# Four graph layers on one core: no copies of single rows by SyncE, and near rows asked for four halves ahead

**Trace summary.** How to read it: one execution, slowest core, us unless ns; L and a number is a source line. 1 busy time by engine, 2 the same in 40 slices (tenths; PEclk the granted TensorE clock), 3 DMA queues, 4 the chain that set the end, 5 groups by cost and what they waited for, 6 DMA issues and landing times.

```text
span 13772.3 us, 49878 instructions
## 1 busy us (share of the span) xinstructions
PE 962.9 (7%) x3313; PEld 687.1 (5%) x3313; DVE 7205.8 (52%) x6973; ACT 5427.3 (39%) x6327; POOL 8519.6 (62%) x8602
## 2 busy tenths in 40 slices
PE   4122222220000000200000010000000000000001
PEld 3111111110000000100000010000000000000001
DVE  8644454446777775788888733433333222222222
ACT  5333333334555554566666523332322222222221
POOL 2466666667777776677777755665655555554554
PEclk7555555555555555555555555555555555555555
DMA  8645555545555554555555523333333222222222
GB/s 304 239 157 174 172 180 162 171 154 159 191 191 191 190 190 151 181 200 200 199 198 198 172 62 90 94 91 87 92 82 84 68 73 71 74 72 74 73 73 72
DMA packets 918375, 1946.12 MB, mean 141 GB/s; under 512 B 336921, under 2 KB 552693, under 8 KB 917620
## 3 DMA queue, kind: packets, MB, share of 16 engines
q1 hardware_dynamic: 586988, 1130.38, 23.7%
q0 software_dynamic: 330944, 812.65, 21.0%
q10 hardware_dynamic: 144, 0.41, 0.0%
HBM read 1203.79 MB, written 740.82 MB: 141 GB/s over the span
## 4 chain that ended last, share of the span: by engine, by line
issue 34%; SPq 26%; POOL 24%; ACT 4%; another core or an unknown queue 4%; DVE 4%; DMA 2%; PE 1%; POOLq 0%; ACTq 0%; DVEq 0%
POOL region L1419 23%; SPq L1745 21%; SPq L1749 3%; SPq L1712 1%; ACT psB L1621 1%; DMA region<-start_rows_by_src 1%; DVE region L692 1%; DVE region L693 1%; SPq L1721 0%; ACT work L1339 0%; ACT work L1608 0%; POOL start_rows_by_dst L1172 0%; PE psR L795 0%; ACT work L1684 0%
## 5 line engine op out<-in xcount | busy, mean ns | idle before, releaser
L1419 POOL DMA_INDIRECT region<-x,ix_s x1597 | 1510.5, 946 | 1410.8 <-DVEq L1511 906.1
L1608 ACT COPY work<-region 128x1664 f32<-128x1664 f32 (+1 forms) x496 | 1166.3, 2351 | 2959.8 <-issue 1320.0
L1419 POOL DMA_INDIRECT region<-h,ix_s x1597 | 1510.5, 946 | 1055.3 <-issue 541.3
L1590 DVE TENSOR_TENSOR_SCAN work<-work,psR 128x1792 f32<-128x1792 f32 (+2 forms) x496 | 1971.4, 3975 | 156.3 <-ACT work L1684 58.2
L1419 POOL DMA_INDIRECT region<-k,ix_s x1612 | 1524.8, 946 | 848.5 <-issue 534.8
L1419 POOL DMA_INDIRECT region<-kv,ix_s x1612 | 1711.5, 1062 | 518.8 <-issue 518.8
L1419 POOL DMA_INDIRECT region<-qm,ix_s x1612 | 1685.1, 1045 | 547.6 <-issue 547.6
L1490 DVE TENSOR_TENSOR_SCAN psB<-psB,work 128x1792 f32<-128x1792 f32 (+1 forms) x496 | 1485.2, 2994 | 401.1 <-ACT psB L1621 197.3
L1684 ACT COPY work<-work 128x1664 f32<-128x1664 f32 (+2 forms) x496 | 1537.3, 3099 | 0.0
L1575 DVE TENSOR_TENSOR psR<-region,psB 128x1664 f32<-128x1664 f32 x124 | 235.1, 1896 | 2084.7 <-ACT psR L1683 1282.1
L1683 ACT COPY psR<-work 128x128 f32<-128x128 f32 (+2 forms) x496 | 188.5, 380 | 2690.8 <-DMA state_p<-work 1934.5
(11 more groups left out here) (343 smaller groups left out, 5187.6 us busy)
## 6 DMA issues: line engine op xcount, KB each, us to landing
region<-start_rows_by_dst SPq DMA_DIRECT2D x248, 832.0 KB
state_p<-work SPq DMA_DIRECT2D x124, 936.0 KB
state_p<-work SPq DMA_DIRECT2D x124, 884.0 KB
region<-start_rows_by_src SPq DMA_DIRECT2D x124, 832.0 KB
start_rows_by_dst<-zero_t SPq DMA_DIRECT2D x62, 1664.0 KB
state_pA<-work SPq DMA_DIRECT2D x124, 832.0 KB
state_p<-work SPq DMA_DIRECT2D x124, 832.0 KB
start_rows_by_src<-zero_t SPq DMA_DIRECT2D x1, 59904.0 KB
```

The lines of the kernel that those rows point to most:

```text
L1419: g_.indirect_dma_start(to[b][:, k, 0:wd_s], None, q.tabs, bass.IndirectOffsetOnAxis(ap=ix_s[b][:, k:k + 1], axis=0))\
L1590: c.do(nc.vector.tensor_tensor_scan(q.st[:, 0:F * (K + 1)], decay_at(q, b)[:, 0:F * (K + 1)], summed[:, 0:F * (K + 1)], 0.0, ALU.mult, ALU ...
L1608: nc.scalar.copy(f_by_t(q.zt, q.HF)[:, :, 1:K + 1].rearrange("p f t -> p t f"), rows_d[b][:, :, :].rearrange("p t w -> p (t w)")[:, 0:K * ...
```

**Starting point.**

| what | value |
|---|---|
| time, median of 3 | 11373.36 us (11373.01 to 11374.85) |
| span of the profiled execution | 13772.3 us |
| GpSimd busy | 8519.6 us (62%) |
| VectorE busy | 7205.8 us (52%) |
| ScalarE busy | 5427.3 us (39%) |
| gathers (L1419), all passes | 8,030 |
| single-row copies (L1745) | 3,840 |
| chain that ended last: L1419 on GpSimd | 23% |
| chain that ended last: L1745 on SyncE's queue | 21% |

**Reference program.**

```python
h = jnp.maximum(_layernorm(x, axis=-1), 0.0)
e = e_src[src] + e_dst[dst]
e = jnp.where(e >= 0, e, NEG_SLOPE * e)
exp_e = jnp.exp(e - e_max[dst])
sum_exp = segment_sum(exp_e, dst, num_segments=num_nodes)
alpha = exp_e / (sum_exp[dst] + EPS)
weighted = alpha[..., None] * h[src]
out = segment_sum(weighted, dst, num_segments=num_nodes)
x = x + out
```

**Patch.** P2 and P3 gather all columns on GpSimd, as the other passes do, and the single-row copies, their loads and the reading of row numbers go. The near load of pair i+2 is asked for in pair i, where it was that of pair i+1, once ScalarE has turned the rows of pair i+1 out of the same buffer; pairs 0 and 1 are asked for ahead of the loop.

```diff
-            def pair(i, short):
+            def pair(i):
                 for b in range(2):
                     g_.wait_ge(*q.on(f"free{b}", i + 1))
...
-                    for k in range(K - (short and b)):
+                    for k in range(K):
                         g_.indirect_dma_start(to[b][:, k, 0:wd_s], None, q.tabs, bass.IndirectOffsetOnAxis(ap=ix_s[b][:, k:k + 1], axis=0))\
...
-            if q.ahead:
-                pair(0, False)
-                pair(1, False)
-                n = q.ahead.pairs
-                with g_.Fori(0, q.ahead.cols) as j:
-                    for u in range(n):
-                        pair(j * n + (u + 2), u == n - 1)
-            else:
-                with g_.Fori(0, IT // 2) as i:
-                    pair(i, False)
+            with g_.Fori(0, IT // 2) as i:
+                pair(i)
...
                 v.wait_ge(*q.rows(b, gathered(q, i, b)))
-                if brought(q, i, b):
-                    v.wait_ge(S("column_in"), 16 * (column_number(q, columns_ahead(q, i) - 1) + 1))
...
-            if q.ahead:
-                sp.wait_ge(S("numbers"), 4)
-                sp.wait_ge(S("dummy_rows"), 16 * NDUMMY)
-                for nm in q.needs:
-                    sp.wait_ge(S(nm[0]), nm[1])
+            if q.near is not None:
+                for b in range(2):
+                    sp.wait_ge(*q.on("made", 3 * b + 1))
+                    near_load(sp, q, 1, b)
 
             def two(i, last):
...
-                if fetch:
-                    a, z = part_of(q, i)
-                    numbers = numbers_of(q, j, a, z)
                 for b in range(2):
-                    if not last and q.near is not None:
-                        sp.wait_ge(*q.on("made", i * 6 + (3 * b + 1)))
-                        near_load(sp, q, i + 1, b)
-                    if brought(q, i, 1) and not b:
-                        column_in_sp(sp, q, columns_ahead(q, i) - 1)
-                    if fetch:
-                        mid = (a + z) // 2
-                        for r in (range(a, mid), range(mid, z))[b]:
-                            row_ahead(sp, q, j, r, numbers[r - a])
+                    if i + 2 < IT // 2 and q.near is not None:
+                        sp.wait_ge(*q.on("made", (i + 1) * 6 + (3 * b + 1)))
+                        near_load(sp, q, i + 2, b)
```

More of the change, by code:

```diff
@@ L165, in graph_layers_kernel @@
         head = sb("head", [P, D])
-        numbers_f = sb("numbers_f", [P, 27])
-        numbers_i = sb("numbers_i", [27, P], I32)
-        numbers_ps = psB[:, 3, 256:256 + P]
         bias2 = [sb(f"bias2_{o}", [P, P]) for o in range(2)]
@@ L300, in graph_layers_kernel @@
         psrow_src = [stat[:, :, :, :].rearrange("p j a h -> p (j a h)")[:, b * K * 12:(b + 1) * K * 12] for b in range(2)]
[L303 to L314, removed]
         keys_dram = dram("keys_in", [2, P, C])
@@ L327, in graph_layers_kernel @@
         x3_t = dram("x3", [NN * P + 1, D])
-        ahead_t = dram("rows_ahead", [OFTEN.cols, P, 288])
         keyrow_t = [dram(f"keyrow{o}", [P, T], I16) for o in range(2)]
@@ L354, in gathers @@
             def gathers(self, b):
-                return K * (IT // 2) - (self.ahead.cols if self.ahead and b else 0)
+                return K * (IT // 2)
             def rows(self, b, value):
@@ L389, in graph_layers_kernel @@
         passes = [PB, PA, P1, P2, P3]
-        AHEAD = {P2: OFTEN, P3: OFTEN}
-        COPIED = {P2: D + 16, P3: D}
         for q in passes:
-            q.ahead = AHEAD[q] if q in AHEAD else None
-        for q in passes:
-            q.ahead_before = sum(p.ahead.cols for p in passes[:passes.index(q)] if p.ahead)
             q.bv, q.abig, q.st, q.psrow, q.zt, q.prod = bv, abig, st, psrow, zt, prod
@@ L1417, in pair @@
                     g_.sem_inc(S("pool_go"), 1)
-                    for k in range(K - (short and b)):
+                    for k in range(K):
                         g_.indirect_dma_start(to[b][:, k, 0:wd_s], None, q.tabs, bass.IndirectOffsetOnAxis(ap=ix_s[b][:, k:k + 1], axis=0))\
                           .then_inc(q.rows(b, 0)[0], 16)
-            if q.ahead:
-                pair(0, False)
-                pair(1, False)
-                n = q.ahead.pairs
-                with g_.Fori(0, q.ahead.cols) as j:
-                    for u in range(n):
-                        pair(j * n + (u + 2), u == n - 1)
-            else:
-                with g_.Fori(0, IT // 2) as i:
-                    pair(i, False)
[L1433 to L1439, removed]
+            with g_.Fori(0, IT // 2) as i:
+                pair(i)
         def gathered(q, i, b):
-            return 16 * (K * (i + 1) - (columns_ahead(q, i) if q.ahead and b else 0))
+            return 16 * K * (i + 1)
         def heads(t, q):
@@ L1722, in near_load @@
                          q.near[0:EP, :].rearrange("(p t) w -> p (t w)", t=T)[:, bass.ds(i * (2 * K * q.HF) + b * K * q.HF, K * q.HF)]).then_inc(q.s(f"near_in{b}"), 16)
[L1724 to L1763, removed]
         def pass_sp(sp, q):
@@ L1785, in two @@
                     zeros_chunk_sp(sp, i)
-                j = i // q.ahead.pairs if q.ahead else 0
-                fetch = q.ahead and j < q.ahead.cols
-                if fetch:
-                    a, z = part_of(q, i)
-                    numbers = numbers_of(q, j, a, z)
-                for b in range(2):
-                    if not last and q.near is not None:
-                        sp.wait_ge(*q.on("made", i * 6 + (3 * b + 1)))
-                        near_load(sp, q, i + 1, b)
-                    if brought(q, i, 1) and not b:
-                        column_in_sp(sp, q, columns_ahead(q, i) - 1)
-                    if fetch:
-                        mid = (a + z) // 2
-                        for r in (range(a, mid), range(mid, z))[b]:
-                            row_ahead(sp, q, j, r, numbers[r - a])
+                for b in range(2):
+                    if i + 2 < IT // 2 and q.near is not None:
+                        sp.wait_ge(*q.on("made", (i + 1) * 6 + (3 * b + 1)))
+                        near_load(sp, q, i + 2, b)
                     if not last and q is P1:
@@ L2313, in _ @@
             v.sem_inc(S("edges_ready"), 1)
-            numbers_dve(v)
             pass_dve(v, PA)
@@ L2344, in _ @@
             carry_act(act, PB)
-            numbers_act(act)
             pass_act(act, PA)
@@ L2371, in _ @@
             carry_pe(pe, PB)
-            numbers_pe(pe)
             carry_pe(pe, PA)
```

**Effect.** New time over old: 1.0032, so close to no change.

The changed kernel takes 11408.5 us (median of 7, 11407.07 to 11412.97) against 11373.82 us for the kernel before (median of 7). The ratio is 1.0032, with a 95% interval of 1.0022 to 1.0041: slower by 34.7 us.

A forecast was written before the change was run, and what follows sets the result against it. The prediction took GpSimd's issuing of gathers to end each pass, with further waits on others in pass B. It summed 11373 + 38 (gathers) - 110 (near rows) = 11301 us and forecast 11300, range 11110 to 11420.

The forecast's parts named there:

- each gathered column adds its pitch: Passes 2 and 3: without the copies GpSimd gathers 15 columns more in each, 30 x 1.28 = 38 us added.
- the copies held nothing back: Passes 2 and 3: SyncE's single-row copies don't delay the timed run, so removing them returns nothing.
- the profiler had stretched these passes: Passes 2 and 3: most of their excess, 2565 and 2884 us against 2044, was taken to be the profiler's.
- the 110 us for the near rows: Pass B: near loads asked for two halves earlier free about a third of GpSimd's 314 us of waits, 110 us.
- The rival that the prediction named: Unprofiled, pass B is already bound by GpSimd and near loads give nothing: 11411 us; slower at all had chance 0.34.
- these two passes: Pass A and pass 1: GpSimd's idle time is all issue, so earlier near rows can't shorten them; pass 1 read likewise.

**Why the prediction was wrong.**

The forecast was faster, 11300 us. The kernel became slower, 11408.5 us, inside the stated range of 11110 to 11420 but on the other side of no change.

**The main cause.** All five passes over the edges last as long as GpSimd needs to issue their gathers, one every 1.248 us (2011.3 us / 1,611 steps), and the change gives GpSimd 30 more: 30 x 1.248 = 37.4 us. With the copies dropped alone the kernel took 11408.94 us against 11370.15; with the same 30 columns neither copied nor gathered it took 11371.72 us. Pass 2 grew from 1992.6 to 2011.0 us and pass 3 from 1992.1 to 2011.0 us, together 37.3 us, and no other pass moved by more than 0.6 us.

**Right: each gathered column adds its pitch.** The prediction put 1.28 us on it and 38 us on thirty. The runs show 1.248 and 37.4; only the gap between two gathers was read too long, 0.33 us for 0.30. The prediction divided all idle time marked "issue" in pass B of a disturbed trace by the number of gathers, and that sum holds stalls of up to 8.6 us.

**Right: the copies held nothing back.** In the kernel before, profiled again, SyncE's queue works off 16 rows in 10.6 to 11.6 us, some 0.7 us a row. That is about 1.3 ms for the 1,920 rows of a pass, beside 1.99 ms of gathers, so there was room. With 30 columns not gathered by GpSimd, the kernel took 11373.04 us when SyncE copied their rows and 11371.72 us when nobody did: the copies were free, and their removal returned nothing. The reason given for it, that the profiler had stretched these passes, was half right: that one profiled execution was stretched, but profiling doesn't do it each time. Profiled again with the copies in, each of the two passes took 1992 us.

**Wrong, and it turned the sign: the 110 us for the near rows.** The near rows are those that SyncE loads for the near end of the edges, once for each half of a pair. The prediction took 314 us of waits of GpSimd in pass B (the first) from the trace, for near rows asked for too late behind a large fill with zeros, and kept a third of it as real. None was real. Profiled again, the unchanged kernel runs pass B in 2011.3 us, with no gap ahead of a gather in a stretch of 1000 us longer than 0.3 us, and ScalarE doesn't wait there for near rows at all. The near loads alone, moved to four halves ahead, gave 11373.04 against 11370.15 us: no gain.

**The step behind it.** The prediction saw that the profiled execution, 13772.3 us, was 2399 us longer than the timed one, 11373.36, and still costed a wait from it, at a third. Nothing in the trace gave the third. The trace itself had signs against it. Its gathers in pass A are busy for 1045 ns each, those in pass B for 946, where undisturbed all take 943 to 945. And two gathers in a row stand 1.25 us apart in it (start in us, length in us; idle time before in brackets):

```profile
11024.85 0.95 POOL L1419 DMA_INDIRECT region<-x,ix_s  x1 [0.30 <-issue]
11026.11 0.95 POOL L1419 DMA_INDIRECT region<-x,ix_s  x1 [0.31 <-issue]
```

8,030 of them take 10038 us, which leaves 11373 - 10038 = 1335 us for all work outside the passes, where that trace had 1494 us (13772.3 less 12278 in the passes). With 110 us of waits on top, 1225 us would be left. The trace alone doesn't rule that out, since the part outside the passes was stretched as well, but the plainest reading was a timed run with no waits at all. Profiled again, the kernel has 1344 us outside its passes (11366.2 less 10022.4). The rival that the prediction named, the thirty gathers alone at 11411 us, is this reading.

**A wait that was real and cost nothing.** In pass A and pass 1 ScalarE does wait for near rows when they are asked for two halves ahead, some 699 us in sum; at four halves ahead it waits some 8 us. The time is the same: 11408.94 and 11408.5 us, both without the copies. ScalarE then waits for VectorE instead (958.3 us in place of 491.7), and GpSimd's gathers still set the time, in pass 1 only just: there a half of the pair takes VectorE and ScalarE in turn 16.19 us, and GpSimd 16.25. The prediction left these two passes out of its sum, rightly. Even with 15 gathers fewer in every pass, the earlier loads gained nothing: the kernel took 0.9966 of the time of the kernel before, and 0.9962 with the later loads.

The Trainium skill, "Perfetto Trace Analysis", section "What 'DMA-bound' means", says that an issuing engine whose track is solid with DMA slices is limited by generating descriptors, not by moving data. The traces agree: GpSimd issues one gather after the other with 0.3 us between, transfers take 33 to 67% of the DMA engines in the passes, and all five passes have one length.

**What to carry to other kernels.**

Compare the span of the profiled execution with the timed one before any wait of it is costed. Where they differ by a fifth, as here, profile again. Then multiply the count of the instruction that you suspect by the spacing of two in a row, and see how much of the timed length that explains. First find the engine that never waits; a wait of another engine is worth nothing until it is shown to hold that one up. Work moved from the bounding engine to an idle queue is worth its full time on the bounding one, as long as the queue keeps up, even where it does the work far more slowly: a row costs SyncE some 700 ns and GpSimd 9.8 (1.248 us / 128), and the trade still gained 37 us.

**What the runs showed of the hardware.**

- GpSimd's pitch for a gather of 128 rows doesn't depend on the row's length between 512 and 1,056 B: rows of 512 B (passes B and 3), 528 B (pass 2), 1,024 B (pass 1) and 1,056 B (pass A) all have 943 to 945 ns busy and 0.30 us between. The Trainium skill, "Perfetto Trace Analysis", section "GPSIMD Engine Instruction", advises to time GpSimd by the spacing of starts; that spacing is 1.248 to 1.250 us in all five passes. The Trainium skill, "DMA: Bandwidth & Descriptors", section "SWDGE vs HWDGE vs iDMA", says that a GpSimd core computes the descriptors in software; equal cost for rows of any of these lengths fits it.
- One execution can be stretched in all its passes: in the disturbed one pass B took 2373 instead of 2011 us and pass 3 2884 instead of 1992, with the same instructions and the same 918,375 DMA packets. VectorE and ScalarE were busy for about as long as in the undisturbed one (7205.8 and 5427.3 us, against 7214.1 and 5416.7). The added time lies in gaps, in GpSimd's issuing (8519.6 against 8159.0 us busy) and in SyncE's queue, where 16 row copies took up to 46.5 us in the stretches looked at, against 10.6 to 11.6. What caused it stays open.
